# Three of five engines run a written-out program of all batches instead of a loop of two

## The diff under test

The loops of GpSimd, ScalarE and TensorE over batches 2 to 29 become loops of the program that writes the kernel: each of the 28 bodies is emitted once, with the batch number as a constant. GpSimd's own step counter is now cleared after each batch and not after each two. VectorE's loop and the DMA queue's loop stay as they are.

```diff
 @block.gpsimd
             body(0, 0, "first")
             body(1, 1, "second")
             step.restart()
-            with pool.Fori(1, B // 2 - 1) as k:
-                body(k * 2, 0, "steady")
-                body(k * 2 + 1, 1, "steady")
+            for k in range(2, B - 2):
+                body(k, k % 2, "steady")
                 step.restart()
             body(B - 2, 0, "steady")
 @block.scalar
-            with act.Fori(1, B // 2 - 1) as k:
-                body(k * 2, 0, "steady")
-                body(k * 2 + 1, 1, "steady")
+            for k in range(2, B - 2):
+                body(k, k % 2, "steady")
             body(B - 2, 0, "steady")
 @block.tensor
-            with pe.Fori(1, B // 2 - 1) as k:
-                body(k * 2, 0, "steady")
-                body(k * 2 + 1, 1, "steady")
+            for k in range(2, B - 2):
+                body(k, k % 2, "steady")
             body(B - 2, 0, "steady")
```

## The computation

```python
qn = q / jnp.maximum(jnp.linalg.norm(q, axis=-1, keepdims=True), 1e-12)
kn = k / jnp.maximum(jnp.linalg.norm(k, axis=-1, keepdims=True), 1e-12)
scores = jnp.einsum('bhqd,bhkd->bhqk', qn, kn)
temp = jax.nn.sigmoid(x.mean(axis=1) @ Wt + bt) + 0.5
scores = scores / temp[:, None, None, :]
vals, idx = jax.lax.top_k(scores, max(1, S // 4))
w = jax.nn.softmax(vals, axis=-1)
...
gate = jax.nn.sigmoid(x @ Wg + bg)
return gate * out + (1.0 - gate) * x
...
x = _layernorm(x + attention(x))
x = _layernorm(x + cross_attention(x, ctx))
x = _layernorm(x + ffn(x))
```

## The kernel as it stood

| | before |
|---|---|
| time, median of 3 runs | 3288.75 us (3284.45 to 3288.78) |
| the profiled execution's own time | 3289.48 us |
| its span | 3287.7 us |
| VectorE (DVE) busy | 2715.1 us, 83% |
| TensorE (PE) busy | 2865.3 us, 87% |
| ScalarE (ACT) busy | 2123.0 us, 65% |
| GpSimd (POOL) busy | 1585.7 us, 48% |
| instruction fetch, queues q8 and q14 | 2.72 MB and 2.97 MB |
| mean granted clock of TensorE | 0.949 of full speed |

### Profiler output for the unedited kernel

The page is one execution under the profiler, slowest core; times in us unless marked ns, Lnnn a source line. Parts: engine busy times, 40 slices in busy tenths (PEclk is TensorE's granted clock), DMA queues, the critical chain, the costliest instruction groups (busy, mean ns, idle before and its releaser), DMA issues. The chain is left out here.

```text
span 3287.7 us, 60208 instructions
## 1 busy us (share of the span) xinstructions
PE 2865.3 (87%) x16154; PEld 1585.4 (48%) x16154; DVE 2715.1 (83%) x10113; ACT 2123.0 (65%) x5970; POOL 1585.7 (48%) x2285
## 2 busy tenths in 40 slices
PE   6799999888898789988988998999988999889745
PEld 4455555444555345544544554555554455445433
DVE  5898988788888888878888897988978888888882
ACT  3677767666677556765766676766766676667631
POOL 3355545444455344554545454554544455445423
PEclk9899999999999899999999999999999999999977
DMA  6000000000000000000000000000000000000000
GB/s 220 8 17 24 24 25 24 22 5 24 24 24 22 4 24 25 24 22 17 11 24 24 25 21 24 6 24 25 24 25 21 18 11 24 24 24 15 11 11 13
DMA packets 43714, 80.63 MB, mean 25 GB/s; under 512 B 3914, under 2 KB 12106, under 8 KB 43186
## 3 DMA queue, kind: packets, MB, share of 16 engines
q1 hardware_dynamic: 41682, 69.18, 6.2%
q0 software_dynamic: 1504, 5.77, 0.5%
HBM read 58.16 MB, written 16.78 MB: 23 GB/s over the span
## 5 line engine op out<-in xcount | busy, mean ns | idle before, releaser
L523 POOL TENSOR_SCALAR probs<-probs,kept_inv 128x256 f32<-128x256 f32 x1024 | 474.9, 484 | 610.6 <-DVE kept_inv L1908 610.6
L790 ACT ACTIVATE scores<-score_ps,neg_guess 128x256 f32<-128x256 f32 x1024 | 397.9, 481 | 240.1 <-DVE kept_inv L1908 196.2
L1870 DVE SCALAR_TENSOR_TENSOR probs<-scores,threshold,probs 128x256 f32<-128x256 f32 x1011 | 434.4, 493 | 135.5 <-ACT unsure_n L816 105.2
L825 ACT ACTIVATE probsT<-work_ps 128x512 f32<-128x512 f32 x512 | 292.8, 597 | 199.4 <-PE work_ps L1124 167.3
L810 ACT ACTIVATE near<-scores 128x256 f32<-128x256 f32 x1024 | 411.3, 417 | 2.5 <-DVE nearest L1837 1.0
L1833 DVE MATCH_REPLACE8 near<-nearest,near 128x256 f32<-128x256 f32 x1024 | 407.0, 408 | 0.0
L1124 PE MATMUL work_ps<-ident,probs 128*128 128x128 f32 x2072 | 330.1, 295 | 70.4 <-POOL probs L523 36.6
L1829 DVE MAX8 nearest<-near 128x8 f32<-128x256 f32 x1024 | 358.3, 411 | 9.8 <-DVE near L1821 8.5
L1837 DVE MAX8 nearest<-near 128x8 f32<-128x256 f32 x1024 | 357.2, 410 | 0.0
L490 POOL TENSOR_TENSOR inv_norm<-sumsq,minus_half 128x32 f32<-128x32 f32 x64 | 351.1, 5486 | 5.3
L1821 DVE TENSOR_SCALAR near<-scores,flip 128x256 int32<-128x256 int32 x1024 | 307.0, 367 | 4.5
(11 more groups left out here) (173 smaller groups left out, 5326.4 us busy)
## 6 DMA issues: line engine op xcount, KB each, us to landing
x_in<-in_x_dram SPq DMA_DIRECT2D x32, 512.0 KB, 3.9
x_res<-in_x_dram SPq DMA_DIRECT2D x32, 512.0 KB, 3.5
out_dram<-rows SPq DMA_DIRECT2D x32, 512.0 KB, 3.0
c_sb<-in_ctx_dram SPq DMA_DIRECT2D x32, 256.0 KB, 2.7
rows<-in_L_ffn_W_dram SPq DMA_DIRECT2D x8, 512.0 KB, 4.9
gate_t<-in_L_ffn_W_dram SPq DMA_DIRECT2D x3, 512.0 KB, 3.4
v_sb<-in_L_ffn_W_dram SPq DMA_DIRECT2D x3, 512.0 KB, 4.2
w_q<-in_L_attn_Wq_dram POOLq DMA_DIRECT2D x1, 1024.0 KB, 10.1
```

What stands on the lines that cost most here:

```text
L523: pool.tensor_scalar(probs[:, s % 2, h, j], probs[:, s % 2, h, j], kept_inv[:, s % 2, n:n + 1], 1.0, ALU.mult, ALU.mult).then_inc(s_pr, 1)
L790: last = act.activation(scores[:, s % 2, h, j], score_ps[:, j, h], ACT.Identity, bias=neg_guess[:, t, n:n + 1])
L825: act.activation(probsT[:, h, 2 * a:2 * a + 2], W[BANK_TP[s][2 * h + a]][:].rearrange("p (h k n) -> p h k n", h=2, k=NT), ACT.Copy).then_i ...
L1870: step.mark(dve.scalar_tensor_tensor(out=probs[:, r, h, j], in0=scores[:, r, h, j], scalar=threshold[:, r, k:k + 1], in1=probs[:, r, h, j] ...
```

## Expected

The prediction took VectorE to bound the kernel, busy 2715.1 of 3287.7 us. Thirteen TensorE loop ends at 3.2 us gave 42 us, with perhaps a few us from register waits and nothing for fetching: 3245 us, range 3225 to 3270 us.

## Timing with the edit

The kernel now needs 2.4% less time.

The changed kernel takes 3208.08 us, median of 3 runs (3206.78 to 3211.29), against 3288.75 us before: a ratio of 0.9757, 95% interval 0.9737 to 0.9776, so about 80 us less. Measured again later beside runs of the kernel before on one chip it took 3203.13 us (ratio 0.9744, 0.9730 to 0.9757).

What follows compares the result with a forecast made beforehand.

Steps and rivals of the forecast that it cites:

- VectorE bounds the kernel, and its own end of the loop stays: Whole kernel: VectorE is busy 2715.1 of 3287.7 us (83%) and keeps its loop, whose ends cost 41.8 us.
- TensorE's end is on VectorE's path, through the out product and GpSimd's subtraction: Ahead of turning the next x: TensorE's 46.7 us idle delays GpSimd's subtraction, for which VectorE waits 71.7 us in all.
- What each of these ends gives back: At each of 13 TensorE loop ends: the smaller of its gap and VectorE's wait, 2.85 to 3.6 us, 42 us in all.
- nothing else lies on the path: At the loop ends: only TensorE's, seen where VectorE waits for GpSimd, got a gain, 42 us; ScalarE's got no term.
- waits on constants may give "a few us more": In the other waits of TensorE, ScalarE and GpSimd: dropping register arithmetic may give a few us, priced by no row.
- The slow side: Written-out programs: instruction fetching stalls 3.6 us once per batch, 54 us more, about 3300 us; chance of slower 0.09.

## Afterwards

### Why the prediction was right in its direction and too small

The main cause of the measured outcome: at each end of the loop TensorE stood 3.1 to 4.6 us and ScalarE about 2 us with nothing to wait for, and VectorE, which bounds the kernel, stood behind each of the two. Written out, these stops are gone. With TensorE and ScalarE alone written out and GpSimd's loop kept, the kernel took 3207.26 us against 3287.38 us before. The forecast was 3245 us (3225 to 3270), and 3208.08 us were measured: a gain of 80.7 us where 43.75 us was forecast, and a time below the range.

**That VectorE bounds the kernel, and its own end of the loop stays: right.** That end cost 41.8 us before and 39.5 us after.

**That TensorE's end is on VectorE's path, through the out product and GpSimd's subtraction: right.** With TensorE's program alone written out, VectorE's wait for the subtraction fell from 71.7 to 11.3 us, the rest being two waits in the last batches that no loop touches.

**What each of these ends gives back, "the smaller of TensorE's gap and VectorE's wait", 3.2 us: mis-sized.** VectorE's wait at these ends was 4.6 us on average, 60.4 us in all instead of 42, and all of it went. It was longer than TensorE's gap (3.6 us on average) at 11 of the 13 ends, and the prediction let the gap cap it. The surplus lies behind the gap: the matmuls from there up to the out product took 4.40 us on average instead of 2.71 us, at a granted clock of 0.50 to 0.66 at twelve ends. The one end that the prediction had read was the exception, at a granted clock of 1.00, with a wait of only 2.85 us. This is read from the trace; no run kept the gap without the slow stretch behind it. The term came out near the measured time all the same: with TensorE's program alone written out the kernel took 43 us less in the median of four runs, and 52.9 us less in the profiled one. That is luck, since a wait taken too small met a loss that was left out: VectorE was idle for 66.2 us less there, and busy for 13.3 us more.

**That nothing else lies on the path: this step failed.** The prediction looked for ends of the loop only where VectorE waited for GpSimd, and gave ScalarE's end no term, without a reason. ScalarE's end stood in the trace, 13 times and 27.5 us ahead of the copy of the turned probabilities, and so did a wait of VectorE 12 times and 26.3 us for TensorE's row moments. Their counts, near the 13 ends of the loop, were the mark. With ScalarE's program alone written out the kernel took 3264.98 us against 3285.63 us, and that wait was gone.

**That waits on constants may give "a few us more": nearly nothing.** With loops of seven rounds and every wait still on a register, two rounds without an end of the loop took 182.3 and 182.2 us, against 181.9 and 182.0 us written out, and all six such rounds were within 0.8 us of the written-out ones. GpSimd's program alone written out changed nothing (ratio 1.0001, 0.9991 to 1.0011).

**A loss that the prediction did not have.** Of the 93.0 us of idle time that VectorE lost, 14.6 us came back as busy time. GpSimd's subtraction now meets one comparison of VectorE 28 times instead of 15, which takes about 1.1 us there instead of 0.29 us: 11.0 us more over the run. Another comparison takes longer in the 15 places where it runs beside GpSimd's scaling of q and k: 5.1 us more. The Trainium skill has a rule for this in SBUF — State Buffer, section "Who interferes with whom": a VectorE instruction with two inputs in SBUF contends with a GpSimd instruction that reads SBUF. Both comparisons are such instructions, and the trace agrees.

**The slow side: the fetching of the larger program did not fall behind.** There is no gap of "issue" ahead of the turning of x in the written-out program. Less was fetched, not more: 5.10 MB over the two instruction queues, where it was 5.69 MB. The queue q8 moved 166 packets of 16 KB before, 148 with seven rounds instead of 14, and 134 with TensorE written out (161 and 162 where only GpSimd or only ScalarE was). From 13 ends to 6 and from 6 to none that is 18 and 14 packets, 2.3 to 2.6 at each end. The other queue, q14, doesn't follow the ends so simply: 362 packets before, 380 with seven rounds, 354 with all three written out, 336 with only ScalarE and 381 with only GpSimd. So the program is streamed from memory in either form, and the end of a loop fetches some of it anew.

That this fetch is what fills the idle time at the end is the likeliest reading, but no experiment isolates it. The kernel before has two kinds of gaps on TensorE. These are the instruction packets inside one of 3.11 us (1030.47 to 1033.58 us) and one of 4.57 us (2223.46 to 2228.03 us), as queue: packets, MB, share of 16 engines:

```profile
q8 instruction: 1, 0.02, 1.8%
q8 instruction: 2, 0.03, 4.7%
```

All ten gaps of 3.05 to 3.58 us have one packet of q8 that begins in them, and the three of 4.52 to 4.57 us have two; another begins within 1 us behind every gap. At each of ScalarE's and VectorE's 13 stops a packet of q14 begins too. The Trainium skill describes such a stall in Runtime: NRT & Kernel Launch, section "Instruction fetch mechanics": fetching runs ahead in sequence only, and a taken branch to a page outside the window has to wait for it. The traces agree with it, at 3.1 to 4.6 us on TensorE, 2.0 to 2.3 us on ScalarE and 2.9 to 3.9 us on VectorE.

### What to carry to other kernels

A hardware loop with rounds as long as these (about 180 to 220 us) costs several microseconds at each end on each of these engines, and only the engines with a chain to the bounding one need to be written out. Where a program can't be written out whole, twice the batches in one round bring about half of the gain (44 of 80 us here). To find what such an end costs, collect every wait of the bounding engine whose count is near the number of rounds, and not only the one beside the most visible gap; then read several ends, since a single one can be the exception. Where the bounding engine's wait is longer than the gap that causes it, look at what runs directly behind the gap and at which clock.

### What the runs showed of the hardware

- TensorE behind a stop of 3 to 4.6 us runs its next matmuls slower: the stretch up to the out product took between 3.25 and 4.95 us at the 13 ends, at a granted clock of 0.50 to 0.66 in twelve of them, and 2.71 us at 1.00 in the changed kernel's timeline at such an edge.
- A count in a register instead of a constant costs the waits next to nothing, under 1 us in a round of about 180 to 220 us on three engines at once.
- The end of a loop has a price of its own on each engine: 2.9 to 3.9 us on VectorE, 2.0 to 2.3 us on ScalarE, 3.1 to 4.6 us on TensorE. TensorE's gap is the longer one (4.52 to 4.57 us) where two 16 KB packets of its instruction queue fall into it, and 3.05 to 3.58 us with one.
- A comparison of 128 columns with two inputs takes 0.29 us on VectorE by itself, and about 1.1 us beside a subtraction of 512 columns on GpSimd.
